# Work ring of four banks by table, and one shared transpose for the short pieces of two expert tiles

### What does this kernel compute?

```python
h = _layernorm(x) * (1 + ca) + sa
q, k, v = heads(h @ Wq), heads(h @ Wk), heads(h @ Wv)
gk = heads(log_sigmoid(h @ Wg1 @ Wg2 + bg2) / 16)
# per chunk of 64 tokens, state S (16 x 16 per head), G = cumsum(gk):
o_inter = (Q * scale * exp(G)) @ S
A = tril((Q * exp(G - Gbase) * scale) @ (K * exp(Gbase - G)).T)
o = o_inter + A @ V
S = S * exp(glast) + (K * exp(glast - G)).T @ V
x = x + ga * ((o * rsqrt(mean(o*o) + EPS) * norm_w * silu(h @ Wgate)) @ Wo)
h = _layernorm(x) * (1 + cb) + sb
top_p, top_i = top_k(softmax(h @ gate_w.T), 2)
y = sum over the two experts e of top_p * ((silu(h @ fc1[e].T) * (h @ fc2[e].T)) @ proj[e].T)
y = y + sigmoid(h @ shared_gate_w.T) * ((silu(h @ shared_fc1.T) * (h @ shared_fc2.T)) @ shared_proj.T)
x = x + gb * y
```

### Which lines change?

Two parts. First, each unit of the ring gets its bank from a table: in the slots 0 to 3 the ring has four banks, the two `work` banks and the last two score banks, and a unit waits for the unit that was last in its bank. The gate logits (Z) become units of the ring, and the key-value products (KV) leave it for the first two score banks, split in two halves between the output projections, the low-rank product and the second output projection. On VectorE the new state is then formed between the two halves of the output addition, ahead of the Z minimum. The K projection is split around the router, and the scores of the first half block stand inside the gate projections. The modulation rows of batch 1 use the output banks. The slot after them keeps two banks.

Second, the two hidden tiles of an expert pair lie in one strip with a gap of 16 zero columns; the 48 last columns of the first and the 48 first of the second are transposed as one. The second tile is split in 48 and 128, so its down weights are held a second time, split at 48 (a further load of 1 MB of rows 48 to 175 into the SBUF of two gate buffers), and the copy of the transposes has 384 columns instead of 512.

```diff
+BANKS = {("G", 0): 0, ("G", 1): 1, ("V", 0): 0, ("HT", 0): 1, ("HT", 1): 0, ("K", 0): 1, ("RT", 0): 0, ("K", 1): 2,
+         ("Q", 0): 3, ("Q", 1): 1, ("V", 1): 0, ("KT", 0): 2, ("KT", 1): 3, ("XT", 0): 1, ("XT", 1): 0, ("WO", 0): 2,
+         ("LR", 0): 3, ("WO", 1): 1, ("Z", 0): 2, ("Z", 1): 3}
...
+        put("G", s, 0)
+        put("G", s, 1)
+        put("V", s, 0)
         if h >= 0:
-            both("HT", h)
+            put("HT", h, 0)
+            put("HT", h, 1)
+        put("K", s, 0)
         if h >= 0:
-            units.append(("RT", h, 0))
-        fill(s, "half")
-        fill(s, "second")
-        if s < NBLK:
-            both("K", s)
-        fill(s, "norm")
-        if s < NBLK:
-            both("Q", s)
-            units.append(("V", s, 1))
-            both("KT", s)
+            put("RT", h, 0)
+        for kind, j in (("K", 1), ("Q", 0), ("Q", 1), ("V", 1), ("KT", 0), ("KT", 1)):
+            put(kind, s, j)
         if s + 1 < NBLK:
-            both("XT", s + 1)
+            put("XT", s + 1, 0)
+            put("XT", s + 1, 1)
         if b >= 0:
-            units.append(("WO", b, 0))
+            put("WO", b, 0)
         if s + 1 < NBLK:
-            units.append(("LR", s + 1, 0))
+            put("LR", s + 1, 0)
         if b >= 0:
-            units.append(("WO", b, 1))
-        if s < NBLK:
-            both("KV", s)
+            put("WO", b, 1)
+        if s + 1 < NBLK:
+            put("Z", s + 1, 0)
+            put("Z", s + 1, 1)
...
+BANK_OF = dict(UNITS)
+LAST_IN_BANK = {key: next((k for k, w in reversed(UNITS[:n]) if w == at), None) for n, (key, at) in enumerate(UNITS)}
...
-        gk = sb("gk", [P, KC, BLK])
+        gate_pair = sb("gate_pair", [P, 2, KC, BLK])
+        gk, er_neg = gate_pair[:, 0, :, :], gate_pair[:, 1, :, :]
+        edn_odd = gate_pair[:, :, :, :].rearrange("p a k (e n) -> p (a k e) n", n=HID)
         er_pos = sb("er_pos", [P, KC, BLK])
-        er_neg = sb("er_neg", [P, KC, BLK])
...
-        esil = part(4 * FE).rearrange("p (a n) -> p a n", a=4)
-        hTe = part(2 * 4 * P).rearrange("p (a n) -> p a n", a=2)
+        hTe = part(2 * 3 * P).rearrange("p (a n) -> p a n", a=2)
+        esil = part(2 * EPW).rearrange("p (a n) -> p a n", a=2)
...
-            return work[TURN[key] % 2]
+            return (work + at_ps[2:])[BANK_OF[key]]
...
+            sp.dma_start(edn_odd, e_down[:, FE1:FE, :].rearrange("e p n -> p e n")).then_inc(ld_ex, 16)
...
+        def hidden(u):
+
+            return esil[:, (u // 2) % 2, (u % 2) * ODD0:(u % 2) * ODD0 + FE]
...
-                v.tensor_copy(hTe[:, w % 2, :], o_ps[w % 2][:, 0:4 * P]).then_inc(hTe_ready, 1)
+                v.tensor_copy(hTe[:, w % 2, :], o_ps[w % 2][:, 0:3 * P]).then_inc(hTe_ready, 1)
...
-                    add_out(b)
+                    add_out(b, 0)
                 else:
                     finish_mod_rows(0)
+                if s < NBLK:
+                    next_state(s)
+                if b >= 0:
+                    add_out(b, 1)
+                else:
                     scale_wo()
                 if s + 1 < NBLK:
                     z_min(s + 1)
-                if s < NBLK:
-                    next_state(s)
...
-            def scores_first(b):
-
-                for q in range(2 * KC):
+            def scores_first(b, first_q, last_q):
+
+                for q in range(first_q, last_q):
                     for j in range(NPAIR):
+                        if q == 0 and j == 0:
+                            pe.wait_ge(kvin_ready, 2 * b + 2)
                         if q == 0 and j == KC:
-                            pe.wait_ge(zabs_done, 2 * b + 2)
-                            pe.wait_ge(zmin_done, 2 * b + 2)
+                            pe.wait_ge(zabs_done, 2 * min(b + 2, NBLK))
+                            pe.wait_ge(zmin_done, 2 * min(b + 2, NBLK))
...
+            def key_values(s, e):
+                if e == 0:
+                    pe.wait_ge(ktok_ready, 2 * s + 2)
+                    pe.wait_ge(v_ready, 2 * s + 2)
+                    if s == 0:
+                        pe.wait_ge(modr_ready, 2)
+                    else:
+                        pe.wait_ge(mln_done, 2 * s)
+                ks = slice(CHUNK * e, CHUNK * (e + 1))
+                for gr in range(KC):
+                    for t in range(TPB):
+                        reg = slice((gr * TPB + t) * 32, (gr * TPB + t + 1) * 32)
+                        for j in range(NPAIR):
+                            r = slice(32 * j, 32 * j + 32)
+                            ins = t_.matmul(at_ps[e][r, reg], ktok[ks, t, gr, r],
+                                            free_dims(vpad[ks, t, gr * NPAIR + j, 0:1], [[48, 2], [1, HEAD]]),
+                                            start=True, stop=True)
+                ins.then_inc(kv_full, 1)
...
+                        scores_first(b, 0, KC)
+                        project(("G", s, 1), wgate_sb, 1, hT, between=lambda: scores_first(b, KC, 2 * KC))
...
+                if s < NBLK:
+                    if s == 0:
+                        pe.wait_ge(ld_wk, 16)
+                    project(("K", s, 0), wk_sb, 0, hT)
...
+                if s < NBLK:
+                    key_values(s, 0)
                 if s + 1 < NBLK:
                     low_rank(s + 1)
+                if s < NBLK:
+                    key_values(s, 1)
...
-                o = o_ps[w % 2]
+                o, hid = o_ps[w % 2], esil[:, w % 2, :]
                 for t in range(tiles):
-                    ins = t_.transpose(o[:, t * P:(t + 1) * P], esil[:, (2 * w + t) % 4, 0:FE0], ident[:, :])
-                for t in range(tiles):
-                    m = CHUNK * t + FE1
-                    ins = t_.transpose(o[0:m, (2 + t) * P:(3 + t) * P], esil[:, (2 * w + t) % 4, FE - m:FE], ident[:, :])
-                ins.then_inc(hTp_full, 1)
+                    f0 = t * (ODD0 + FE1)
+                    t_.transpose(o[:, t * P:(t + 1) * P], hid[:, f0:f0 + P], ident[:, :])
+                m = FE1 if tiles == 1 else CHUNK + FE1
+                t_.transpose(o[0:m, 2 * P:3 * P], hid[:, P:P + m], ident[:, :]).then_inc(hTp_full, 1)
...
+                    main = edn_odd if t else edn[:, 0, :, :]
                     t_.matmul(work[t][:, 0:HID], hTe[:, w % 2, t * P:(t + 1) * P],
-                              edn[:, 0, bass.ds(e[t], 1), :].rearrange("p a n -> p (a n)"), start=True, stop=False)
+                              main[:, bass.ds(e[t], 1), :].rearrange("p a n -> p (a n)"), start=True, stop=False)
...
-                    ins = t_.matmul(work[1][:, 0:HID], hTe[r, w % 2, 3 * P:4 * P], edn_odd[r, w % 2, :],
+                    ins = t_.matmul(work[1][:, 0:HID], hTe[r, w % 2, 2 * P:3 * P], tail_odd[r, w % 2, :],
```

More of the change, by code:

```diff
@@ L47 @@
 FE1 = FE - FE0
+ODD0 = P + CHUNK
+EPW = ODD0 + FE
 XPAIRS = EGRP // 2
@@ L55 @@
 SH_F = [(f * P, min(P, FS - f * P)) for f in range(FTS)]
+BANKS = {("G", 0): 0, ("G", 1): 1, ("V", 0): 0, ("HT", 0): 1, ("HT", 1): 0, ("K", 0): 1, ("RT", 0): 0, ("K", 1): 2,
+         ("Q", 0): 3, ("Q", 1): 1, ("V", 1): 0, ("KT", 0): 2, ("KT", 1): 3, ("XT", 0): 1, ("XT", 1): 0, ("WO", 0): 2,
+         ("LR", 0): 3, ("WO", 1): 1, ("Z", 0): 2, ("Z", 1): 3}
 def unit_order():
-    units = [("MODC", 0, 0)]
-    def both(kind, blk):
-        units.extend([(kind, blk, 0), (kind, blk, 1)])
-    def fill(s, place):
-        for part, blk, i in FILL.get((s, place), ()):
-            units.extend([("SD", blk, i)] if part == "D" else [("SA", blk, i)] + [("SB", blk, i)][:i < FTS - 1])
@@ L68, in unit_order, with put, turn, part @@
-    both("XT", 0)
-    units.append(("LR", 0, 0))
-    for s in range(NBLK + 1):
-        b, h = s - 1, s - 2
-        if s < NBLK:
-            both("G", s)
-        fill(s, "gates")
-        if s < NBLK:
-            units.append(("V", s, 0))
+    units = [(("MODC", 0, 0), 0)]
+    def put(kind, blk, j):
+        units.append(((kind, blk, j), BANKS[kind, j]))
+    def turn(*keys):
+        for key in keys:
+            units.append((key, 1 - units[-1][1] % 2))
+    def part(kind, blk, i):
+        turn(*([("SD", blk, i)] if kind == "D" else [("SA", blk, i)] + [("SB", blk, i)][:i < FTS - 1]))
@@ L77, in unit_order @@
+    def fill(s, place):
+        for kind, blk, i in FILL.get((s, place), ()):
+            part(kind, blk, i)
+    for kind, j in (("XT", 0), ("XT", 1), ("LR", 0), ("Z", 0), ("Z", 1)):
+        put(kind, 0, j)
+    for s in range(NBLK):
+        b, h = s - 1, s - 2
+        put("G", s, 0)
+        put("G", s, 1)
+        put("V", s, 0)
         if h >= 0:
-            both("HT", h)
+            put("HT", h, 0)
+            put("HT", h, 1)
+        put("K", s, 0)
         if h >= 0:
-            units.append(("RT", h, 0))
@@ L92, in unit_order @@
         if b >= 0:
-            units.append(("WO", b, 0))
+            put("WO", b, 0)
         if s + 1 < NBLK:
-            units.append(("LR", s + 1, 0))
+            put("LR", s + 1, 0)
         if b >= 0:
```

(113 more changed lines are left out.)

4 lines of the change are left out of this document (1 added, 3 removed).

### Where does the old version spend its time?

The page is one execution under the profiler, slowest core; times in us unless marked ns, Lnnn a source line. Parts: engine busy times, 40 slices in busy tenths (PEclk is TensorE's granted clock), DMA queues, the critical chain, the costliest instruction groups (busy, mean ns, idle before and its releaser), DMA issues.

```text
span 457.3 us, 9813 instructions
## 1 busy us (share of the span) xinstructions
PE 401.1 (88%) x3848; PEld 245.4 (54%) x3849; DVE 238.7 (52%) x559; ACT 146.0 (32%) x295; POOL 147.7 (32%) x249
## 2 busy tenths in 40 slices
PE   3988889898989998998799999825999999999785
PEld 3434565575547575645544744612466666666353
DVE  3167556698588469221652552002255565565467
ACT  2566627444644422162022311000243333333000
POOL 8304104110510051020000057773017677677400
PEclk9999899998999799799899999975999999999899
DMA  8999000000000000084000012323023333321097
GB/s 262 296 309 240 3 5 1 3 3 4 0 3 4 1 1 4 2 268 114 0 0 0 2 47 106 107 106 106 0 83 105 89 122 97 84 92 47 32 313 238
DMA packets 31230, 37.72 MB, mean 82 GB/s; under 512 B 4176, under 2 KB 28115, under 8 KB 31189
## 3 DMA queue, kind: packets, MB, share of 16 engines
q1 hardware_dynamic: 27780, 28.63, 21.2%
q0 software_dynamic: 3408, 8.51, 5.3%
HBM read 21.15 MB, written 16.90 MB: 83 GB/s over the span
## 4 chain that ended last, share of the span: by engine, by line
PE 70%; DVE 8%; ACT 6%; another core or an unknown queue 6%; issue 4%; DMA 4%; SPq 1%; DVEq 0%; POOLq 0%; ACTq 0%
PE work L1295 13%; PE at_ps L1630 11%; PE work L1325 7%; PE work L1305 4%; PE work L1651 4%; PE work L1499 4%; PE at_ps L1360 3%; PE work L1653 3%; PE work L1445 3%; DMA arena<-ys_tokens 2%; PE at_ps L1348 2%; PE at_ps L1614 2%; PE work L1436 2%; PE o_even L1413 2%
## 5 line engine op out<-in xcount | busy, mean ns | idle before, releaser
L582 POOL DMA_INDIRECT ys_tokens<-er_pos,goal_u x39 | 43.8, 1123 | 44.3 <-DVE er_pos L1218 38.5
L1305 PE MATMUL work<-sdn_sb,hs 128*128 128x256 f32 x192 | 48.5, 396 | 8.9 <-issue 4.7
L1630 PE MATMUL at_ps<-arena 128*128 x156 | 54.5, 472 | 0.4 <-ACT arena L802 0.4
L553 POOL DMA_INDIRECT xs_sorted<-h2tok,pos_u x32 | 31.6, 987 | 72.0 <-DVE pos_u L910 62.6
L984 DVE TENSOR_TENSOR hs<-work,hs 128x512 f32<-128x512 f32 (+1 forms) x24 | 16.6, 692 | 63.8 <-PE work L1295 50.4
L598 ACT ACTIVATE hs<-work 128x512 f32<-128x512 f32 (+1 forms) x24 | 14.3, 596 | 103.1 <-PE work L1295 85.5
L1305 PEld LDWEIGHTS work<-sdn_sb,hs 128*128 128x128 f32 x192 | 34.0, 189 | 22.5 <-issue 12.4
L516 POOL TENSOR_TENSOR sq<-sq,sg 128x512 f32<-128x512 f32 x8 | 10.0, 1276 | 100.1 <-issue 100.1
L1295 PE MATMUL work<-h2T,sup_sb 128*128 128x512 f32 x80 | 37.9, 623 | 0.6 <-DVE hs L984 0.3
L1630 PEld LDWEIGHTS at_ps<-arena 128*128 128x128 f32 x156 | 26.5, 190 | 14.9 <-issue 6.6
L806 ACT ACTIVATE arena<-at_ps 128x176 f32<-128x176 f32 x39 | 12.4, 318 | 59.7 <-PE at_ps L1630 43.6
(11 more groups left out here) (225 smaller groups left out, 776.8 us busy)
## 6 DMA issues: line engine op xcount, KB each, us to landing
xs_sorted<-arena SPq DMA_DIRECT2D x10, 526.0 KB, 10.3
h2tok<-xs_sorted SPq DMA_DIRECT2D x20, 263.0 KB
arena<-ys_tokens SPq DMA_DIRECT2D x8, 512.0 KB, 7.3
arena<-in_e_up SPq DMA_DIRECT2D x8, 352.0 KB, 5.4
x_sb<-in_x SPq DMA_DIRECT2D x4, 512.0 KB, 7.4
out_rows<-x_sb SPq DMA_DIRECT2D x16, 128.0 KB, 4.8
sup_sb<-in_s_up SPq DMA_DIRECT2D x2, 640.0 KB, 4.7
hs<-in_wmod SPq DMA_DIRECT2D x1, 1024.0 KB, 8.2
```

What stands on the lines that cost most here:

```text
L553: g.indirect_dma_start(out=xs_dram, out_offset=bass.IndirectOffsetOnAxis(ap=pos_u[:, k, t:t + 1], axis=0), in_=h2tok[:, t, :], in_offset=N ...
L582: g.indirect_dma_start(out=ys_dram, out_offset=bass.IndirectOffsetOnAxis(ap=goal_u[:, i:i + 1], axis=0), in_=yout[:, q % 2, u, :], in_offs ...
L1305: ins = t_.matmul(o[:, t * HID:(t + 1) * HID], hs[0:m, f, tk], sdn_sb[0:m, f, :], start=(f == 0), stop=(f == FTS - 1))
L1630: ins = t_.matmul(at_ps[2 + u % 2][:, 0:2 * FE], xT[:, u % 2, k * P:(k + 1) * P], eup[:, bass.ds(e, 1), k, :].rearrange("p a n -> p (a n)" ...
```

### What were the times without the change?

| what | value |
|---|---|
| time, median of 3 runs (lowest to highest) | 461.17 us (458.25 to 461.62) |
| the profiled execution: time, span | 459.07 us, 457.3 us |
| granted TensorE clock, mean | 0.95 |
| TensorE matmul busy | 401.1 us (88%) |
| TensorE weight load busy | 245.4 us (54%) |
| VectorE, ScalarE, GpSimd busy | 238.7, 146.0, 147.7 us |
| chain that ended last: TensorE, VectorE, ScalarE | 70%, 8%, 6% |

### What happened to the run time?

Run time went down by 3.0%.

The changed kernel takes 446.78 us (median of 4 runs, 444.07 to 448.71) against 461.08 us (median of 4, 458.25 to 461.62). The ratio is 0.970, with a 95% interval of 0.963 to 0.976: 3.0% faster. A second comparison on another chip gave 447.94 us against 460.23 us, ratio 0.974 (0.969 to 0.979).

The account below looks back on a forecast made before the run. The prediction took TensorE to bound both the attention slots and the expert stage. From 461.2 us it subtracted 2.1 us for the experts and 3.6 us for attention, giving 455.5 us, range 450.5 to 459.5 us.

Parts of the forecast that it names:

- the attention term: Attention slots: 3.6 us gained, kept out of 6.8 us of waits in the old ring order.
- TensorE bounds both places: Slot 2 and expert stage: TensorE bounds the kernel, busy 32.16 of 35 us and 101.53 of 105 us.
- The experts give 2.1 us: Expert stage: one short transpose fewer per pair, about 0.11 us for each of 19 full pairs, 2.1 us in all.
- Of 6.8 us of waits, 3.6 us are kept: Attention slots: the new order fills all three waits, 6.8 us together, but hands part back, leaving 3.6 us.
- The three waits that it named: Attention: 3.4 us before the gate projection, 1.9 us before the second key transpose, 1.5 us before the router.
- the scores behind the Z minimum: Slot borders: scores wait for the Z minimum behind the new state on VectorE; about 1 us returns at each of three.
- The wait behind the mean squares: Before the output projection: a TensorE that runs ahead meets the near chain through the mean squares; no separate size given.
- some 2.8 us a slot: Attention slots: the limit on what each can give back, TensorE's idle time, from 32.16 of 35 us busy in slot 2.
- The attention slots can give back only their idle time: Attention slots: TensorE bounds them, so only idle time, some 2.8 us a slot, can be gained.

### Why was the prediction wrong: the attention term was too small and left out TensorE's busy time?

**The outcome and its main cause.** The kernel became 3.0% faster (461.08 to 446.78 us), where 455.5 us and a range of 450.5 to 459.5 us were forecast. The main cause is the ring of four PSUM banks in the attention slots: with the two reorderings (the first K product moved ahead of the router; the state product and the new state moved forward) undone, so that only the bank table, the moved key-value bank, the moved modulation rows and the split scores stay of the attention part, the kernel still took 448.64 us beside 447.94 us for the whole change and 460.23 us for the kernel before. The expert part took 459.82 us by itself, against 460.5 us. What the banks give is idle time of TensorE: in the profiled execution without the reorderings the five attention slots had 11.4 us of it, against 18.7 us before, with the same 172.6 us of busy time. They give it at the same clock: the mean over six executions was 0.945, over ten of the kernel before 0.944.

**"TensorE bounds both places": right.** It is busy for 35.0 of 36.6 us in slot 1 after the change, and its chain still carries 69% of the span.

**"The experts give 2.1 us": right.** One short transpose of 0.11 us is left of two, and the stage from its first transpose to the next stage's tail product went from 106.1 to 103.6 us. This part alone measured a ratio of 0.997 (0.993 to 1.001), which is too coarse to confirm it by itself, but in its profiled execution the stage took 103.6 us as well.

**"Of 6.8 us of waits, 3.6 us are kept": the step that failed.** The whole attention term of the sum was 3.6 us. The three waits that it named (3.4 us before the gate product, 1.9 us before the second key transpose, 1.5 us before the router) all went. What came back were 1.3 us in the scores behind the Z minimum, where 3 us were reckoned, and 1.1 us before a transpose of the next x rows. The wait behind the mean squares did not appear in slots 0 to 3. The idle time of the five slots fell by 5.7 us in the profiled execution of the change, and by 7.3 us with the banks alone. The limit of "some 2.8 us a slot" was also read too low: it came from 35 us in the middle of slot 2, and the whole slot, with its borders, has 4.2 us of idle time (43.42 - 39.19).

**"The attention slots can give back only their idle time": the second step that failed.** It put the busy time at nothing, as work that no order can change. In the profiled pair the five slots lost 6.8 us of busy time besides the 5.7 us of idle time, on the same work (length 191.3 to 178.7 us, busy 172.6 to 165.8 us). Such a gain is not in every execution: another of the changed kernel (448.68 us) had 169.4 us busy, 3.2 us less than before. The rows of the kernel before hinted at the reason: the clock column of slot 2 stood at 0.95, not 1.00. The granted clock, at its upper level (2.4 GHz) in most of the slots, fell to half (1.2 GHz) at 49, 107, 148, 182 and 189 us. At 49 us the fall came behind a gap of 0.57 us in the key-value products and a wait of 0.66 us for the state; at 107 us behind a gap of 0.41 us before the transposes and a wait of 0.79 us for their copies, with the router's 9-column products and a gap of 0.59 us after them. Summed over every microsecond from 20 to 200 us, one less the clock makes 10.2 us before and 1.7 us after, where only one fall is left, at 176 us in slot 4. The two K products behind the router took 5.03 us in slot 2 of the kernel before; at full clock they take 3.70 us.

That the clock does this and isn't a bystander is shown by adding work: the kernel before, with two products whose result is never read (1.8 us together) put into the router's wait in two slots, took 453.71 us against 460.5 us (ratio 0.988, 0.980 to 0.996), and the falls behind the router were gone. The Trainium skill, page "TensorE: Matmul & The Clock Gate", section "A second HAM failure mode: psum-queue depth-cycling", describes a bf16 kernel whose TensorE idles briefly between groups of matmuls as it cycles through PSUM banks, often enough for its clock to swing between the two levels. The trace of the kernel before agrees, with its five falls in the slots. But more banks were not what ended them here: four banks without the reorderings still had three falls in slots 1 to 3. What goes with them is the router's wait of 0.7 to 0.8 us in slots 2 and 3. In the profiled executions of the four kernels that have it, the clock fell there eight times of eight; where a product stands in the wait, not once of eight.

So the change has two effects, and only the first shows in the time. The banks take away idle time. The reorderings raise the clock (0.957 on the mean with them, 0.945 without), in the traces by the K product in the router's wait, and yet the whole change is not measurably faster than the banks alone (447.94 against 448.64 us). In the profiled executions of the two it had less busy time (169.4 against 172.6 us) but more idle time (13.0 against 11.4 us), and its slots began 1.7 us later (20.4 against 18.7 us).

**What no term of the sum held.** In the profiled pair 2.5 us were handed back later, in two stretches whose TensorE work the change leaves as it is: 1.2 us from 199 us on, where the clock was 0.90 after and 0.95 before (the further 1 MB of weights lands there, but it did so with the banks alone too, at a DMA share of 0.11 against 0.12, and the clock was 0.95), and 1.3 us while the tokens are scattered. There TensorE's down products of the shared expert stood still eight times for 0.8 to 2.2 us with nothing that the profile shows as awaited, 13.7 us in all (before three times, 4.7 us in all), and ended at 303.75 us, after VectorE had come free at 301.7 us; before, VectorE was the last (312.7 us, with the products done at 304.8 us). What holds them was not tried.

**What stays open.** The parts of the bank change were not tried one by one: the two further banks, the key-value products on banks of their own and the scores inside the gate product. Nor was it tried why the higher clock of the whole change brings no time; the shares above come from single executions, and these differ. With the first K product put back behind the router the clock fell there in the profiled execution (450.62 us, mean clock 0.955), and two other executions of the same kernel took 446.4 and 446.7 us at 0.962, as the changed one does. So one trace is no measure of the clock's share.

The early state product, the most laborious part of the new order, brought nothing that can be seen: with it undone the kernel took 442.99 us (ratio 0.964, 0.958 to 0.969), at least as fast.

### What carries over to other kernels?

Read the granted clock beside the busy share before calling an engine's busy time fixed: waits of under a microsecond, when they stand next to small products, can make the large products behind them a third slower (5.03 against 3.70 us here), and then filling such a wait can be worth more than its own length. Compare the mean clock over several executions before giving it the credit: here the change with the larger gain left it as it was. Give the results of a pipelined TensorE more banks before reordering the work by hand. To test whether the clock matters, put useless products of fitting length into a wait: if the kernel gets faster, it does.

### What did the runs show of the hardware that was not expected?

- Added TensorE work made the kernel faster by 1.2% (0.4 to 2.0%).
- Short waits went with half-clock stretches of 3 us and more: a wait of 0.7 to 0.8 us before the router's small products was followed by a fall in each of eight cases, and without the wait there was none in eight.
- The place of a fall varies between executions of the same instructions: the border before slot 1 (49 us) in one profiled execution of the old ring, the border before slot 2 (87 us) in two others, whose slot 1 has the same instructions and is 38.4 us long instead of 40.3 us.
- The time of one kernel goes with its mean clock: on one chip the changed kernel took 446.01 us at 0.962 and 450.29 us at 0.950. Between kernels it need not: at 0.950 one execution with the banks alone took 446.69 us on that chip.
- A low clock does not always cost its whole shortfall. The changed kernel without the early state took 35.7 us for slot 1 at full clock; with the banks alone, which missed 3.4 us by the clock in the same slot (0.91 of 37.4 us), it took 1.7 us more. The router's sixteen 9-column instructions took 3.10 us around a fall, and 1.85 us at full clock.
- In slot 0, while the inputs load (DMA share 0.98), the key-value products stood still for 2.2 us after the change, with no wait shown. At the slot's end they did so for 0.5 us. What held them was not tried.
